# A layer norm moved between engines and new orders in the loop body of a transformer layer with a mixture of experts

**Trace summary.** One profiled execution on the slowest core, in us unless ns is written; L12 is line 12 of the kernel. 1 busy time (PEld: TensorE's weight loads), 2 busy tenths in 40 slices (PEclk: granted clock), 3 DMA queues, 4 the chain that ended last, 5 costly groups with the idle time before them and its releaser, 6 DMA issues.

```text
span 554.9 us, 12918 instructions
## 1 busy us (share of the span) xinstructions
PE 421.6 (76%) x4099; PEld 308.5 (56%) x4099; DVE 307.0 (55%) x1043; ACT 288.2 (52%) x696; POOL 329.7 (59%) x532
## 2 busy tenths in 40 slices
PE   3687988898998889888979875208778678778760
PEld 2445665565565556555655543107767578766560
DVE  6456576656667665767565612334555545443193
ACT  1116665665666665676655654206656566653053
POOL 5503365776776766778675776632555556656283
PEclk9998898897898998899887877556888978888995
DMA  3603276532122222223201000522222223220642
GB/s 85 159 24 79 60 211 175 127 93 70 56 79 69 71 80 67 65 71 84 69 21 31 21 26 15 182 78 76 66 71 73 71 78 83 74 72 19 226 155 76
DMA packets 74143, 45.94 MB, mean 83 GB/s; under 512 B 12849, under 2 KB 69955, under 8 KB 74076
## 3 DMA queue, kind: packets, MB, share of 16 engines
q1 hardware_dynamic: 66008, 34.29, 22.9%
q0 software_dynamic: 4544, 8.44, 4.7%
q10 hardware_dynamic: 3524, 2.39, 1.5%
HBM read 18.61 MB, written 14.28 MB: 59 GB/s over the span
## 4 chain that ended last, share of the span: by engine, by line
PE 42%; DVE 13%; issue 12%; POOL 9%; SPq 6%; DMA 6%; ACT 4%; another core or an unknown queue 3%; ACTq 2%; DVEq 1%; POOLq 0%
PE M L1379 6%; PE O L1210 6%; PE M L1187 6%; DVE row_max L908 4%; PE S L1372 4%; PE G L1237 4%; PE S L1152 4%; PE M L1191 3%; PE G L1218 3%; DMA q_stack<-shift_t 3%; POOL sorted_rows L668 3%; PE S L1160 2%; POOL probs L611 2%; DVE y_rows L1107 2%
## 5 line engine op out<-in xcount | busy, mean ns | idle before, releaser
L908 DVE TENSOR_REDUCE row_max<-M 128x2 f32<-128x512 f32 (+1 forms) x192 | 127.5, 676 | 41.7 <-PE M L1191 38.9
L712 ACT ACTIVATE probs<-S 128x768 f32<-128x768 f32 x128 | 102.3, 806 | 43.9 <-PE S L1160 26.2
L678 POOL DMA_INDIRECT results<-y_rows x78 | 78.6, 1007 | 65.9 <-DVE y_rows L1107 47.0
L1187 PE MATMUL M<-k_stack,q_stack 64*128 64x128 bf16 (+1 forms) x512 | 73.4, 273 | 22.1 <-DVE row_max L908 19.4
L611 POOL TENSOR_SCALAR_AFFINE_SELECT probs<-probs 128x256 f32<-128x256 f32 x128 | 49.6, 412 | 63.5 <-ACT probs L712 62.8
L668 POOL DMA_INDIRECT sorted_rows<-x,row_no x64 | 63.7, 995 | 25.1 <-issue 15.6
L811 ACT ACTIVATE hT<-S,probs 128x128 f32<-128x128 f32 x156 | 52.7, 383 | 27.4 <-PE S L1372 17.0
L1379 PE MATMUL M<-probs,hT 128*128 128x128 f32 x312 | 57.0, 313 | 12.9 <-DVE y_rows L1107 12.3
L1372 PE MATMUL S<-rows_t,probs 128*128 128x128 f32 x312 | 58.1, 317 | 7.8 <-ACT hT L811 4.6
L1210 PE MATMUL O<-probs,diag 128*32 128x256 f32 (+1 forms) x1024 | 63.1, 371 | 0.6 <-DVE row_chosen L951 0.6
L1191 PE MATMUL M<-ident_fold,mask_m 64*128 64x128 bf16 (+1 forms) x384 | 59.8, 261 | 0.0
(11 more groups left out here) (192 smaller groups left out, 741.5 us busy)
## 6 DMA issues: line engine op xcount, KB each, us to landing
q_stack<-diag SPq DMA_DIRECT2D x96, 64.0 KB
rows<-sorted_rows SPq DMA_DIRECT2D x78, 64.5 KB
k_stack<-diag SPq DMA_DIRECT2D x78, 64.0 KB
xin<-in_L_attn_target_dram SPq DMA_DIRECT2D x16, 128.0 KB, 2.4
xres<-in_L_attn_target_dram SPq DMA_DIRECT2D x16, 128.0 KB, 2.4
q_stack<-results SPq DMA_DIRECT2D x8, 256.0 KB, 5.8
k_stack<-results SPq DMA_DIRECT2D x8, 256.0 KB, 6.7
out_dram<-probs SPq DMA_DIRECT2D x8, 256.0 KB, 2.3
```

What stands on the lines that cost most here:

```text
L678: pool.indirect_dma_start(results, bass.IndirectOffsetOnAxis(ap=y_rows[:, slot, D:ROW].bitcast(U32), axis=0), y_rows[:, slot, 0:D], None, ...
L712: act.activation(probs[:, n].rearrange("p (a q) -> p a q", a=2), S[n % 2][:, :].rearrange("p (a q) -> p a q", a=2)[:, :, 0:T + P], ACT.Exp ...
L908: dve.tensor_reduce(row_max[:, (r - 2) % R, a, g0:g0 + ng, half], M[a][:, :].rearrange("p (h k) -> p h k", h=ng), X, ALU.max).then_inc(m_r ...
L1187: pe.matmul(bank[:, j * keys:j * keys + keys], q_stack[rows, b, g0 + j, half * P:half * P + P], k_stack[rows, b, g0 + j, 0:keys], start=(j ...
```

**Old kernel.**

- time, median of 3 runs: 557.84 us (556.78 to 559.05)
- the profiled execution: 556.76 us, span 554.9 us
- granted TensorE clock, mean: 0.858
- PE busy: 421.6 us, 76%
- PEld busy: 308.5 us, 56%
- DVE busy: 307.0 us, 55%
- ACT busy: 288.2 us, 52%
- POOL busy: 329.7 us, 59%

**Task.**

```python
# x: (16, 256, 128) float32; 16 heads of 8; 14 experts, hidden size 256, top 2
def attention_block(x):
    q, k, v = split(x @ w_qkv)
    scores = (q @ k.T) * (1.0 / sqrt(8))            # causal
    proj = softmax(scores) @ v @ w_proj + b_proj
    y = proj + x
    return (y - mean(y)) * rsqrt(var(y) + 1e-5) * ln_gamma + ln_beta

def expert_block(x):
    probs = softmax(x @ gate_w.T)
    top2_p, top2_i = top_k(probs, 2)
    w = top2_p / max(sum(top2_p), 1e-10)
    all_out = gelu(x @ w1 + b1) @ w2 + b2           # per expert
    return clip(x + w[0] * all_out[top2_i[0]] + w[1] * all_out[top2_i[1]], -100, 100)

x = layernorm(x + attention_block(x))
x = layernorm(x + expert_block(x))
```

**Patch.** The passes of y's norm are divided anew. DVE computes yg = (y - mean) * gamma right behind the moments, and ys = yg * rstd + x_beta between `reduce(2)` and `reduce(3)`, each as one scalar_tensor_tensor for each of the two row tiles. POOL keeps var + eps and the power between them; its negated mean, its centre and its passes yg and ys are gone, and so is ACT's yn. The orders in the body are changed in these places: on POOL the small operations of the second norm come to the head of unit 4, ahead of the mask of the probabilities, and x_beta moves from unit 3 to unit 4; on ACT the copy of the shifts comes first of the copies of unit 7; on DVE the statistics of the second norm come one `reduce` later; on PE the transpose of the shifts comes ahead of the value products in unit 7, the transpose of x comes between the maxima pieces 1 and 2, and the projection ahead of pieces 3 and 4. The diff, without the removed tensors and semaphores (neg_mean, centre1, yn, centred, yn_done):

```diff
@@ -602,6 +597,14 @@
 
             def body(t, r, lap):
                 for u in range(NP):
+                    if u == 4 and on(t - 5):
+                        pool.wait_ge(stats2_done, 2 * TT * (t - 4))
+                        pool.tensor_scalar(var_eps2[:, :], moments2[:, :, 1], EPS, None, ALU.add).then_inc(var2_done, 1)
+                        pool.tensor_scalar(neg_mean2[:, :], moments2[:, :, 0], -1.0, None, ALU.mult).then_inc(var2_done, 1)
+                        pool.wait_ge(var2_done, 2 * (t - 4))
+                        pool.tensor_tensor(rstd2[:, :], var_eps2[:, :], minus_half[:, 0:TT], ALU.pow).then_inc(rstd2_done, 1)
+                        pool.wait_ge(rstd2_done, t - 4)
+                        pool.tensor_tensor(centre2[:, :], neg_mean2[:, :], rstd2[:, :], ALU.mult).then_inc(centred2, 1)
                     s, n = s_unit(t, u)
                     if on(s) and n % 2 == 0:
                         pool.wait_ge(exp_done, NP * s + n + 1)
@@ -611,20 +614,17 @@
                             last = pool.affine_select(out=diag, in_=diag, compare_op=ALU.is_ge, fill=0.0, base=0,
                                                       pattern=[[0, 2], [1, P]], channel_multiplier=-1)
                         last.then_inc(masked, 1)
+                    if u == 4 and on(t - 4):
+                        after(pool, ys_done, t - 4)
+                        pool.tensor_tensor(x_beta[:, :, :], xres[:, r], beta_all[:, None, :].broadcast_to([P, TT, D]),
+                                           ALU.add).then_inc(residuals, 1)
                     if u == 0 and on(t - 5):
                         pool.wait_ge(stats_done, 2 * TT * (t - 4))
+
+                        after(pool, ys_done, t - 5)
                         pool.tensor_scalar(var_eps[:, :], moments[:, :, 1], EPS, None, ALU.add).then_inc(var_done, 1)
-                        pool.tensor_scalar(neg_mean[:, :], moments[:, :, 0], -1.0, None, ALU.mult).then_inc(var_done, 1)
-                        pool.wait_ge(var_done, 2 * (t - 4))
+                        pool.wait_ge(var_done, t - 4)
                         pool.tensor_tensor(rstd[:, :], var_eps[:, :], minus_half[:, 0:TT], ALU.pow).then_inc(rstd_done, 1)
-                        pool.wait_ge(rstd_done, t - 4)
-                        pool.tensor_tensor(centre1[:, :], neg_mean[:, :], rstd[:, :], ALU.mult).then_inc(centred, 1)
-                    if u == 2 and on(t - 5):
-                        pool.wait_ge(yn_done, t - 4)
-                        pool.tensor_tensor(yg[:, :, :], yn[:, :, :], gamma_all[:, None, :].broadcast_to([P, TT, D]),
-                                           ALU.mult).then_inc(yg_done, 1)
-                        pool.wait_ge(yg_done, t - 4)
-                        pool.tensor_tensor(ys[:, :, :], yg[:, :, :], x_beta[:, :, :], ALU.add).then_inc(ys_done, 1)
                     if u == (0 if early(t) else 3) and on(t):
 
                         if t >= R:
@@ -635,25 +635,13 @@
                         zero_keys(range(2, R))
                     if u == 3 and t == 1:
                         more_constants()
-                    if u == 4 and on(t - 5):
-                        pool.wait_ge(stats2_done, 2 * TT * (t - 4))
-                        pool.tensor_scalar(var_eps2[:, :], moments2[:, :, 1], EPS, None, ALU.add).then_inc(var2_done, 1)
-                        pool.tensor_scalar(neg_mean2[:, :], moments2[:, :, 0], -1.0, None, ALU.mult).then_inc(var2_done, 1)
-                        pool.wait_ge(var2_done, 2 * (t - 4))
-                        pool.tensor_tensor(rstd2[:, :], var_eps2[:, :], minus_half[:, 0:TT], ALU.pow).then_inc(rstd2_done, 1)
-                        pool.wait_ge(rstd2_done, t - 4)
-                        pool.tensor_tensor(centre2[:, :], neg_mean2[:, :], rstd2[:, :], ALU.mult).then_inc(centred2, 1)
                     if u == 3 and on(t - 4):
                         if t == 4:
                             pool.wait_ge(weights_in, 80)
                         pool.wait_ge(xres_in[r], 16 * ((t - 4) // R + 1))
 
                         after(pool, y_ready, t - 4)
-                        xr = xres[:, r]
-                        pool.tensor_tensor(x_bproj[:, :, :], xr, bproj_all[:, None, :].broadcast_to([P, TT, D]),
-                                           ALU.add).then_inc(residuals, 1)
-                        after(pool, ys_done, t - 4)
-                        pool.tensor_tensor(x_beta[:, :, :], xr, beta_all[:, None, :].broadcast_to([P, TT, D]),
+                        pool.tensor_tensor(x_bproj[:, :, :], xres[:, r], bproj_all[:, None, :].broadcast_to([P, TT, D]),
                                            ALU.add).then_inc(residuals, 1)
                     for n in {4: (0,), 5: (1,), 6: (2,), 7: (3,)}.get(u, ()) if on(t - 6) else ():
 
@@ -715,12 +703,6 @@
                     if u == 1 and on(t) and not early(t):
                         act.wait_ge(xT_ready, t + 1)
                         act.copy(xT[:, r], G[:, 0:T]).then_inc(xT_copied, 1)
-                    if u == 1 and on(t - 5):
-
-                        act.wait_ge(centred, t - 4)
-                        for i in range(TT):
-                            last = act.activation(yn[:, i], y[:, i], ACT.Identity, bias=centre1[:, i:i + 1], scale=rstd[:, i:i + 1])
-                        last.then_inc(yn_done, 1)
                     if u == (0 if early(t) else 2) and on(t):
                         act.wait_ge(qk_ready, t + 1)
 
@@ -771,17 +753,6 @@
                     if u == 6 and on(t - 4):
                         act.wait_ge(on_turned, t - 3)
                         act.copy(heads_n_t[:, :], G[:, 0:T]).then_inc(on_copied, 1)
-                    if u == 7 and on(t - 5):
-                        act.wait_ge(x2_done, t - 4)
-                        act.copy(x2[:, (r - 5) % R, 1, :, 0:D], x2[:, (r - 5) % R, 0, :, 0:D]).then_inc(x2_twice, 1)
-                        act.copy(x2_all[:, t - 5].rearrange("p (i d) -> p i d", i=TT), x2[:, (r - 5) % R, 0, :, 0:D]).then_inc(x2_kept, 1)
-                    if u == 7 and t == B + 4:
-                        pad_experts(act, range(ACT_PADS, 2 * ACT_PADS))
-                    if u == 7 and on(t - 3):
-                        act.wait_ge(pv_done, 4 * (t - 3) + 2)
-
-                        after(act, o_turned, 2 * (t - 3))
-                        act.copy(heads_t[:, 0:2], O[:, :].rearrange("p (k q) -> p k q", k=2)).then_inc(o_copied, 1)
                     if u == 7 and on(t - 2):
                         act.wait_ge(shift_turned, t - 1)
                         after(act, shifted, 32 * (t - 1 - R))
@@ -791,6 +762,17 @@
                             b = (r - 2) % R
                             for w in range(2):
                                 act.dma_start(q_stack[SHIFT + w:P:TILE, b], shift_t[w * 2 * NP * TT:(w + 1) * 2 * NP * TT, b]).then_inc(shifted, 16)
+                    if u == 7 and on(t - 5):
+                        act.wait_ge(x2_done, t - 4)
+                        act.copy(x2[:, (r - 5) % R, 1, :, 0:D], x2[:, (r - 5) % R, 0, :, 0:D]).then_inc(x2_twice, 1)
+                        act.copy(x2_all[:, t - 5].rearrange("p (i d) -> p i d", i=TT), x2[:, (r - 5) % R, 0, :, 0:D]).then_inc(x2_kept, 1)
+                    if u == 7 and t == B + 4:
+                        pad_experts(act, range(ACT_PADS, 2 * ACT_PADS))
+                    if u == 7 and on(t - 3):
+                        act.wait_ge(pv_done, 4 * (t - 3) + 2)
+
+                        after(act, o_turned, 2 * (t - 3))
+                        act.copy(heads_t[:, 0:2], O[:, :].rearrange("p (k q) -> p k q", k=2)).then_inc(o_copied, 1)
 
             run(act, body)
 
@@ -939,10 +921,13 @@
                     for i in range(TT):
                         dve.bn_stats(stats[:, i], y[:, i]).then_inc(stats_done, 1)
 
-                    after(dve, centred, t - 5)
                     wait_apart(dve, stats_done, (2 * TT) * (t - 5) + TT)
                     for i in range(TT):
                         dve.bn_aggr(moments[:, i], stats[:, i]).then_inc(stats_done, 1)
+                    dve.wait_ge(stats_done, 2 * TT * (t - 4))
+                    for i in range(TT):
+                        dve.scalar_tensor_tensor(out=yg[:, i], in0=y[:, i], scalar=moments[:, i, 0:1], in1=gamma_all[:, :],
+                                                 op0=ALU.subtract, op1=ALU.mult).then_inc(yg_done, 1)
 
                 reduce(1)
                 reduce(2)
@@ -954,6 +939,14 @@
                     dve.wait_ge(both_done, t - 5)
                     with nc.allow_low_precision("counts are small"):
                         dve.tensor_reduce(seen[1 - q], both[:, q].rearrange("p k e -> p e k"), X, ALU.add).then_inc(seen_done, 1)
+                if on(t - 5):
+                    dve.wait_ge(rstd_done, t - 4)
+                    dve.wait_ge(yg_done, TT * (t - 4))
+                    dve.wait_ge(residuals, 2 * (t - 4))
+                    for i in range(TT):
```

(46 more changed lines are left out.)

**Forecast.** The prediction took the loop's bodies, about 18.1 us each, to be bound by hand-overs, with no single engine filling one. Its terms, -6-5-4+5 = -10 us, gave 548 us, with a range of 538 to 558 us.

**Effect.** Change in run time: -4.1%.

| | before | changed |
|---|---|---|
| time, median of 10 runs each | 556.32 us (546.77 to 560.69) | 532.62 us (526.28 to 541.47) |
| ratio, 95% interval | | 0.9593 (0.9501 to 0.9684) |
| profiled execution, span | 556.76 us, 554.9 us | 530.26 us, 528.5 us |

What follows compares the result with a forecast made beforehand.

Steps and rivals of the forecast that it cites:

- Shifts sent earlier: In the loop's bodies, PE's transpose and ACT's copy put first start the copy about 1.1 us earlier; 6 us gained.
- The norm off POOL and ACT: Between moments and ys, two POOL passes, ACT's yn and a centre leave the chain, shortening DVE's wait; 5 us gained.
- POOL's second power ahead of the mask: On POOL, the power precedes a mask waiting for ACT; x2 starts about 1 us earlier, partly hidden; 4 us gained.
- DVE's four passes: On DVE, four added 128x128 passes at 276 ns, 1.1 us in a body; 5 us charged after cover.
- The projection's move, counted only as cover for DVE: On PE, the projection's 2.0 us, now ahead of the maxima, should cover about two thirds of DVE's added passes.
- the three waits that I used: In 190 us: DVE for POOL's ys 7.5, PE for the shifts' DMA 8.0, ACT for POOL's centre 14.1; all shorten.

**Why the prediction was wrong in size.**

The direction was right; the forecast was 10 us faster, measured were 24 us (556.32 to 532.62 us, ratio 0.9593, 0.9501 to 0.9684). Two steps of the forecast failed above all. It put the new places of the projection and of the transpose of x on PE at nothing, where putting them back costs 19 us; and it counted 6 us for shifts that are sent earlier, where putting them back costs nothing. That the direction came out is in part luck: with the norm's move alone, the forecast's second largest term, the kernel was no faster.

**The main cause.** On PE the transpose of x and the projection stood behind pieces of the row maxima, and on ACT the pass yn, with its wait for POOL's centre, stood ahead of the copy of the projection out of PSUM; the gain comes from removing both. Neither removal does much alone: with the new order on PE alone (transpose of x and projection ahead of those pieces) the kernel took 548.3 us (0.9936 of before), with the norm's move alone 560.8 us (1.007), with both 537.1 us (0.9575), which the whole change (0.9593) does not beat. With the old order on PE put back in the changed kernel it took 551.5 us (0.9896).

The two meet in the work on PSUM bank G, which forms a ring in each body of the loop: x turned, copied out, projected, copied out and split, heads turned, heads projected, y read, and the next x turned. A lap took 19.12 us before and 17.54 us after (mean of 11 bodies each), and 1.6 us in each of sixteen bodies is 25 us. Of the 1.6 us, 1.2 lie between y's end and the first turn of heads (10.84 and 9.64 us). DVE, which had waited 20.0 us in 13 bodies for the copy of the projection, no longer waits for it. That figure is a sign and not the gain: in the changed kernel the split starts 1.48 us behind the end of the copy, before 0.03 us, so part of what one step gained was lost at the next; and with the norm's move alone the wait fell to 10.9 us while the kernel became slower.

The Trainium skill, TensorE: Matmul & The Clock Gate, section "Architectural detail", has ACT and DVE as strict first-in first-out queues; the trace agrees: in one body with yn ahead, the copy started 1.70 us after the projection had ended, in one with yn behind, 0.04 us.

Three things stay open. The new order on PE moves both the transpose of x, which started 1.50 us behind y's end before and 0.44 us after, and the projection, and no run moves one alone. The place of yn holds up not only the copy but also an exponential of the scores between the two, which started 1.84 us behind the projection's first matmul with yn ahead and 0.02 us with yn behind. And that bank G is what sets the period is inferred from these runs; none gave its steps a second bank.

**Shifts sent earlier, forecast 6 us: no gain seen.** The step that failed was to count PE's waits for a DMA (8.0 us in the stretch looked at, 9.4 us from 34 to 295 us) as time of the kernel. They fell to 0.7 us, and the shifts were copied 1.4 us earlier (2.39 and 1.01 us behind their end), somewhat more than the 1.1 us forecast. With the old order of the shifts in the changed kernel the waits came back (9.5 us), and the kernel took 532.6 us, the same (0.9568 against 0.9593 of before). Free of one wait PE takes up others, here 11.3 us for the copy of x, where the kernel with the old shifts has 1.5 us.

**The norm off POOL and ACT, forecast 5 us: the place was wrong.** I counted the chain from the moments to ys. What counted is that yn stood on ACT ahead of the copy out of G and of an exponential. With the norm wholly on ACT and POOL as before, and only yn moved behind that copy, the kernel with the projection's new order took 532.5 us (0.9679) instead of 548.3 (0.9936), a gain of 16 us with not one POOL pass removed. And since the projection was late before, yn hid behind it: the stretch from the projection's first matmul to the end of its copy is 2.44 us with yn and 2.24 us without while the projection's order is old, but 3.16 us and 1.93 us when it is new. The copy itself started 0.11 us behind the projection's end before, and 1.16 us with the projection's new order alone (means of 11 bodies). So the norm's move alone had next to nothing to free.

**POOL's second power ahead of the mask, forecast 4 us: not seen, not excluded.** The wait of ACT for that centre fell from 14.1 to 5.3 us (140 to 330 us), but the kernel without this order and without the shifts' and the statistics' (norm and projection's order alone) had the same ratio, 0.9575 (0.946 to 0.9691). Its interval leaves room for 4 us. With the old norm these three orders may carry more: with all orders the ratio was 0.9744 (0.9614 to 0.9875), with the projection's order alone 0.9936 (0.9896 to 0.9976).

**DVE's four passes, forecast 1.1 us in a body and a charge of 5 us: the price was too low, the charge was not measured by itself.** They took 436 and 467 ns in the mean (352 and 349 in the median) and not the 276 ns of the multiplication out of PSUM from which I reckoned, so some 1.4 to 1.8 us in a body. With the rest of the norm's move and nothing else they made the kernel 0.7% slower (ratio 1.007; medians 560.8 against 558.3 us). That is the charge less whatever the shorter chain gave back. Beside the projection's order part of them falls into time in which DVE had stood still.

**The projection's move, counted only as cover for DVE: the missing term, 19 us.** I named its 2.0 us on PE as something that hides DVE's passes, and did not ask what waits for the projection. With this order put back, and the transpose of x with it, the kernel took 551.5 us, and with both in place 532.6 us. The row for that stood in the list of waits of the kernel before: DVE's split waited 10.9 us for ACT's copy of the projection from 140 to 330 us, longer than two of the three waits that I used (8.0 and 7.5 us).

**The clock, not in the forecast: part of the gain, its size open.** Mean granted clock of the loop between the first and the last copy of the shifts, before (34.80 to 316.93 us) and after (34.80 to 294.77 us); the columns are us, busy PE, PEld, DVE, ACT, POOL, granted clock, DMA share, GB/s.

```profile
34.80:316.93 282.13, 249.09 (x2955) 165.90 (x2955) 183.05 (x550) 169.27 (x319) 180.44 (x337) 0.89 0.30 78
```

```profile
34.80:294.77 259.97, 233.92 (x2931) 156.94 (x2935) 198.29 (x594) 162.34 (x290) 155.75 (x281) 0.93 0.32 85
```

The loop is 22.2 us shorter of the 26.4 us between the two profiles; where the other 4.2 us come from stays open. The loop has 61 us at 1.2 GHz before and 38 us after. The projection, which is in the ring, takes 2.07 us at the lower level and 1.13 at the higher, in both kernels. But the changed kernel with the old shifts spent about 50 us of its loop at 1.2 GHz and was as fast, and the kernel with the projection's order alone spent 40 us there and took 548.3 us, so the clock cannot be the main cause.

**What to carry to other kernels.**

Find the ring: follow one scarce buffer (here a PSUM bank that six steps share) through a whole period, and ask of each step what stands ahead of it on its engine. A wait counts only if the step of the ring behind it comes late because of it: 9 us of waits of the busiest engine, PE, were removed and brought back here for nothing. Two gates in series on one step are worth little singly and much together, so undo the parts of a change one at a time and also add them one at a time before calling a part useless. And when an instruction is moved in an engine's queue, list everything that it passes, not only the step that the move is meant for.

**What the runs showed of the hardware.**

In the changed kernel the granted clock fell behind pauses of PE, but not behind every one. From 130 to 285 us PE paused 1 us or more around 138, 155, 171, 189, 206, 222, 242, 261, 278 and 281 us; 1.2 GHz followed at 172, 223, 244, 264 and 281 us, and not at 138, 155, 189 and 206. The Trainium skill, TensorE: Matmul & The Clock Gate, section "What's actually happening", says that the clock follows how busy PE has been lately; the trace agrees in that every one of these lower stretches stands behind a pause, and it leaves open why like pauses in like bodies end differently. Nor did every fall follow a pause of 1 us: in the kernel before, the clock fell at 89.6 us behind three pauses of 0.38, 0.23 and 0.49 us, with none longer close before.

A scalar_tensor_tensor on DVE over 128x128 float32 with both tensors in SBUF took 352 ns in the median, a tensor_tensor of the same size with one of them in PSUM 276 ns.
